# Two-layer graph attention with a residual layer norm: loads, splits and the first weight product reordered, and layer 2's weights transposed from quadrant loads by VectorE

### Which function is being tuned?

```
h = x
for l in (0, 1):
    Wh, Ws = split(h @ W[l], 2, axis=-1)          # 2048x256 each
    a = softmax(Wh @ Ws.T, axis=-1) * adj          # 2048x2048
    h = leaky_relu(a @ Wh + h, 0.01)
out = layernorm(x + h, axis=-1)
```

### Which lines change?

The loads are W[0] in two halves, x in parts of 4, 4 and 8 tiles, the first half of W[1], adj tile 0, W[1] once more as four loads that put 32x32 blocks in place, then adj tile 1. TensorE's warm-up is 6 (then 3) matmuls of 512 columns on a zeroed tile in place of 12 (then 6) transposes of the identity. The first M is made in parts, its high x high products ahead of the transposes of x. `project(0, 0)` and `project(0, 1)` move ahead of one pair of transposes each, and a projection waits for the keys of each of its halves by itself. W[1] is no longer transposed on TensorE: VectorE transposes the 32x32 blocks in two instructions among the `store_y`, and its rounding and rest move behind `wh` part 3. On GpSimd one addition is put one split later at the end of layer 1.

```diff
-    X_PARTS = [(0, 2), (2, 6), (6, 10), (10, T)]
-    WARM_UP, STAY_WARM = 12, 6
+    X_PARTS = [(0, 4), (4, 8), (8, T)]
+    WARM_UP, STAY_WARM = 6, 3
+    w1_dram = W[1].rearrange("(n r) (j q c) -> q r j n c", r=BLK, q=A, c=BLK)
...
-        def wT_bank(l, h):
-            return pv[:, h, :] if l == 0 else scores[:, 2 + h, :]
-
-        m_bank = [scores[:, 0, :], tp[:, 0, :]]
+        def wT_raw(l, h):
+            return pv[:, h, :] if l == 0 else moved[:, 1, 2 + h, :]
+
+        m_halves = [scores[:, 0:2, 0:D], tp[:, 0, :].rearrange("p (k i) -> p k i", k=K)]
...
+            load_w(0, 0)
+            load_w(0, 1)
             load_x(0)
-            load_w(0)
             load_x(1)
             load_x(2)
-            load_x(3)
-            load_w(1)
+            load_w(1, 0)
             load_adj(0, 0)
+            for q in range(A):
+                sp.dma_start(moved[q * BLK:(q + 1) * BLK, 1, 0:2, :].rearrange("r h (m n c) -> r (h m) n c", m=K, c=BLK),
+                             w1_dram[q]).then_inc(w1_quads_loaded, 16)
             load_adj(1, 1)
...
                     split_probsT(l, T - 2, 0)
                     split_probsT(l, T - 2, 1)
+                    split_probsT(l, T - 2, 2)
                     add_x(l, T - 3, 1)
-                    split_probsT(l, T - 2, 2)
                     split_probsT(l, T - 2, 3)
...
+            def transpose_w1(h):
+                dve.wait_ge(w1_quads_loaded, 16 * A)
+                nc.vector.transpose(wT_raw(1, h), moved[:, 1, h, :]).then_inc(w1_blocks_ready, 1)
...
+            nc.vector.memset(wh[:, 0, :].bitcast(F32), 0.0).then_inc(zeros_ready, 1)
             wT_rest(0, 0)
             wT_rest(0, 1)
+            keys_rest(0, 0)
             keys_rest(0, 1)
             m_rest(0)
+            wh_rest(0, 0)
             keys_rest(0, 2)
+            wh_rest(0, 1)
             keys_rest(0, 3)
-            wh_rest(0, 0)
-            wh_rest(0, 1)
             store_y(0, 0)
             keys_rest(0, 4)
             keys_rest(0, 5)
             wh_rest(0, 2)
-            wT_rest(1, 0)
-            wT_rest(1, 1)
             keys_rest(0, 6)
             keys_rest(0, 7)
             store_y(0, 1)
+            transpose_w1(0)
             store_y(0, 2)
+            transpose_w1(1)
             store_y(0, 3)
             for l in range(L):
                 last = l == L - 1
                 wh_rest(l, 3)
+                if l == 0:
+                    wT_rest(1, 0)
+                    wT_rest(1, 1)
...
             def transpose_w(l):
-                pe.wait_ge(w_loaded[l], 16)
                 for h in range(2):
+                    pe.wait_ge(w_loaded[2 * l + h], 16)
...
+            def m_products(l, k, a, b, first=False, final=False):
+
+                for m in range(K):
+                    mm = nc.tensor.matmul(m_halves[l][:, k, :], a[:, m, k * P:(k + 1) * P], b[:, m, :],
+                                          start=first and m == 0, stop=final and m == K - 1)
+                return mm
+
+            def first_m_high():
+
+                pe.wait_ge(wT_hi_ready, 2)
+                (a_hi, _), (b_hi, _) = wT(0, 0), wT(0, 1)
                 for k in range(K):
+                    m_products(0, k, a_hi, b_hi, first=True)
...
-                pe.wait_ge(keys_split, l * U + 4 * h + 2 * f + 2)
                 pe.wait_ge(wa_split, l + 1)
...
                 for i in range(2):
+                    pe.wait_ge(keys_split, l * U + 4 * h + 2 * f + i + 1)
...
-                if l == 0 and n == 1:
-                    pe.wait_ge(wT_split, 2 * L)
...
+            def warm():
+                nc.tensor.matmul(tp[:, 0, :], wh[:, 0, 0:P], wh[:, 0, :], start=True, stop=True)
+
+            pe.wait_ge(zeros_ready, 1)
+            for _ in range(WARM_UP):
+                warm()
             pe.wait_ge(consts_ready, 2)
-            for _ in range(WARM_UP):
-                nc.tensor.transpose(tp[:, 0, 0:P], ident[:], ident[:])
-            transpose_x(0, 0)
             transpose_w(0)
             for _ in range(STAY_WARM):
-                nc.tensor.transpose(tp[:, 1, 0:P], ident[:], ident[:])
+                warm()
+            first_m_high()
+            transpose_x(0, 0)
             transpose_x(0, 1)
-            make_m(0)
+            first_m_low()
+            project(0, 0)
             transpose_x(0, 2)
+            project(0, 1)
             transpose_x(0, 3)
-            project(0, 0)
-            project(0, 1)
             queries(0, 0)
             transpose_x(0, 4)
             transpose_x(0, 5)
             project(0, 2)
-            transpose_w(1)
             transpose_x(0, 6)
             transpose_x(0, 7)
             queries(0, 1)
...
                 if l == 0:
-                    make_m(1)
+                    second_m()
```

More of the change, by code:

```diff
@@ L93, in gat_resnorm_kernel @@
         normed = sb("normed", [P, 2, D])
-        w_loaded = [sem(f"w_loaded{l}") for l in range(L)]
+        w_loaded = [sem(f"w_loaded{i}") for i in range(2 * L - 1)]
         x_loaded = [sem(f"x_loaded{i}") for i in range(len(X_PARTS))]
@@ L99, in gat_resnorm_kernel @@
         out_stored = [sem("out_stored0"), sem("out_stored1")]
+        zeros_ready = sem("zeros_ready")
         consts_ready = sem("consts_ready")
@@ L103, in gat_resnorm_kernel @@
         wT_ready = sem("wT_ready")
+        w1_quads_loaded = sem("w1_quads_loaded")
+        w1_blocks_ready = sem("w1_blocks_ready")
         wT_hi_ready = sem("wT_hi_ready")
@@ L195, in load_x, with load_w @@
                 sp.dma_start(x_all[:, 0, part, :], x_dram[:, part, :]).then_inc(x_loaded[i], 16)
-            def load_w(l):
-                sp.dma_start(w_raw[:, l, :, :], w_dram[l]).then_inc(w_loaded[l], 16)
+            def load_w(l, h):
+                half = slice(h * D, (h + 1) * D)
+                sp.dma_start(w_raw[:, l, :, half], w_dram[l][:, :, half]).then_inc(w_loaded[2 * l + h], 16)
             def load_adj(t, b):
@@ L208, in move_quadrants @@
                         sp.wait_ge(probsT_ready, C * (g - 1))
+                    if c == 0 and isinstance(s, int) and g == 1:
+                        sp.wait_ge(wT_split, 2 * L)
                     for a in range(A - 1):
@@ L216, in store_out @@
                 sp.dma_start(out_dram[t], normed[:, b, :]).then_inc(out_stored[b], 16)
+            load_w(0, 0)
+            load_w(0, 1)
             load_x(0)
-            load_w(0)
             load_x(1)
             load_x(2)
-            load_x(3)
-            load_w(1)
+            load_w(1, 0)
             load_adj(0, 0)
+            for q in range(A):
+                sp.dma_start(moved[q * BLK:(q + 1) * BLK, 1, 0:2, :].rearrange("r h (m n c) -> r (h m) n c", m=K, c=BLK),
+                             w1_dram[q]).then_inc(w1_quads_loaded, 16)
             load_adj(1, 1)
-            sp.wait_ge(wT_ready, 4)
+            sp.wait_ge(wT_ready, 2)
             sp.wait_ge(wa_split, L)
@@ L262, in split_wa @@
             def split_wa(l):
-                pool.wait_ge(w_loaded[l], 16)
+                pool.wait_ge(w_loaded[2 * l], 16)
                 nc.gpsimd.tensor_copy(wa_hi[:, l, :, :], w_raw[:, l, :, 0:D]).then_inc(wa_hi_ready, 1)
@@ L367, in wT_round @@
             def wT_round(l, h):
-                act.wait_ge(wT_ready, 2 * l + h + 1)
+                if l == 0:
+                    act.wait_ge(wT_ready, h + 1)
+                else:
+                    act.wait_ge(w1_blocks_ready, h + 1)
                 hi, _ = wT(l, h)
-                nc.scalar.copy(hi, by_k(wT_bank(l, h))).then_inc(wT_hi_ready, 1)
+                nc.scalar.copy(hi, by_k(wT_raw(l, h))).then_inc(wT_hi_ready, 1)
             def m_round(l):
                 act.wait_ge(m_ready, l + 1)
-                nc.scalar.copy(m_hi[:, l, :, :], by_k(m_bank[l])).then_inc(m_hi_ready, 1)
+                nc.scalar.copy(m_hi[:, l, :, :], m_halves[l]).then_inc(m_hi_ready, 1)
             def keys_round(l, u):
@@ L449, in move_last_quadrants @@
                 if isinstance(s, int) and g == 0:
-                    act.wait_ge(wT_ready, 2 * L)
+                    act.wait_ge(wT_ready, 2)
                     act.wait_ge(wa_split, L)
+                if isinstance(s, int) and g == 1:
+                    act.wait_ge(wT_split, 2 * L)
                 for c in range(C):
@@ L476, in step @@
                         move_last_quadrants(l, s, b)
-            keys_round(0, 0)
             wT_round(0, 0)
             wT_round(0, 1)
+            keys_round(0, 0)
             keys_round(0, 1)
             m_round(0)
+            wh_round(0, 0)
             keys_round(0, 2)
+            wh_round(0, 1)
             keys_round(0, 3)
-            wh_round(0, 0)
-            wh_round(0, 1)
             store_y(0, 0)
@@ L490, in _ @@
             wh_round(0, 2)
-            wT_round(1, 0)
-            wT_round(1, 1)
             keys_round(0, 6)
@@ L501, in _ @@
                 wh_round(l, 3)
+                if l == 0:
+                    wT_round(1, 0)
+                    wT_round(1, 1)
```

(42 more changed lines are left out.)

### What does the profiler show before the change?

The page is one execution under the profiler, slowest core; times in us unless marked ns, Lnnn a source line. Parts: engine busy times, 40 slices in busy tenths (PEclk is TensorE's granted clock), DMA queues, the critical chain, the costliest instruction groups (busy, mean ns, idle before and its releaser), DMA issues.

```text
span 425.8 us, 8256 instructions
## 1 busy us (share of the span) xinstructions
PE 416.0 (98%) x2234; PEld 360.4 (85%) x2234; DVE 331.2 (78%) x626; ACT 213.8 (50%) x507; POOL 236.7 (56%) x273
## 2 busy tenths in 40 slices
PE   7999999999999999999999999999999999999994
PEld 6888888888888888888889888888888888888894
DVE  2635898888888888888554579988898989898865
ACT  3523656545454545555434355654645555555560
POOL 2100167656565666665551005886777777777672
PEclk9999999999999999999999999999999999999999
DMA  8501677666666666665420067866866676666401
GB/s 275 219 0 39 197 218 211 192 187 201 198 189 197 188 193 188 189 197 161 125 95 0 8 196 212 238 198 186 227 197 210 193 210 187 213 186 214 144 12 38
DMA packets 33399, 71.62 MB, mean 168 GB/s; under 512 B 8800, under 2 KB 12896, under 8 KB 29280
## 3 DMA queue, kind: packets, MB, share of 16 engines
q1 hardware_dynamic: 27424, 63.20, 49.0%
q10 hardware_dynamic: 5952, 8.13, 7.4%
HBM read 36.70 MB, written 2.10 MB: 91 GB/s over the span
## 4 chain that ended last, share of the span: by engine, by line
PE 88%; POOL 3%; DVE 3%; issue 2%; DMA 1%; ACT 1%; ACTq 0%; SPq 0%; POOLq 0%; DVEq 0%
PE pv L931 25%; PE scores L897 13%; PE scores L898 13%; PE scores L899 13%; PE pv L943 13%; POOL probsT_lo L280 2%; PE scores L875 2%; PE scores L877 2%; PE scores L876 2%; DMA x_all<-in_x_dram 1%; PE pv L856 1%; PE pv L857 1%; PE pv L855 1%; PE tp L837 1%; DVE bank_max L579 1%
## 5 line engine op out<-in xcount | busy, mean ns | idle before, releaser
L280 POOL TENSOR_TENSOR probsT_lo<-probsT,probsT_hi 128x512 fp32r<-128x512 f32 x124 | 161.3, 1328 | 8.3 <-ACT probsT_hi L422 4.2
L441 ACT ACTIVATE scores<-scores,neg_max 128x512 f32<-128x512 f32 x128 | 84.5, 660 | 99.0 <-DVE neg_max L584 99.0
L931 PE MATMUL pv<-wh,probsT_hi 128*128 128x512 f32 x496 | 117.8, 390 | 0.0
L931 PEld LDWEIGHTS pv<-wh,probsT_hi 128*128 128x128 f32 x496 | 92.9, 188 | 19.2
L272 POOL TENSOR_TENSOR yT_lo<-yT,yT_hi 128x256 fp32r<-128x256 f32 x32 | 23.8, 743 | 140.9 <-ACT yT_hi L403 140.9
L601 DVE TENSOR_TENSOR probs<-scores,adj_sb 128x512 f32<-128x512 f32 x128 | 82.4, 684 | 25.1 <-ACT scores L441 24.8
L579 DVE TENSOR_REDUCE bank_max<-scores 128x1 f32<-128x512 f32 x128 | 86.8, 686 | 18.7 <-PE scores L899 17.0
L897 PE MATMUL scores<-keys_hi,yT_hi 128*128 128x512 f32 x256 | 100.2, 391 | 0.3 <-DVE probs L601 0.3
L898 PE MATMUL scores<-keys_lo,yT_hi 128*128 128x512 f32 x256 | 99.9, 390 | 0.0
L899 PE MATMUL scores<-keys_hi,yT_lo 128*128 128x512 f32 x256 | 99.6, 389 | 0.0
L618 DVE STREAM_TRANSPOSE probsT<-moved 128x512 f32<-128x512 f32 x124 | 77.0, 678 | 0.1
(11 more groups left out here) (85 smaller groups left out, 365.9 us busy)
## 6 DMA issues: line engine op xcount, KB each, us to landing
adj_sb<-in_adj_dram SPq DMA_DIRECT2D x32, 1024.0 KB, 5.2
moved<-probs SPq DMA_DIRECT2D x372, 64.0 KB, 2.0
moved<-probs ACTq DMA_DIRECT2D x124, 64.0 KB, 2.7
out_dram<-normed SPq DMA_DIRECT2D x16, 128.0 KB, 4.9
moved<-in_L_gnn_W_stack_dram SPq DMA_DIRECT2D x2, 512.0 KB, 6.8
x_all<-in_x_dram SPq DMA_DIRECT2D x2, 512.0 KB, 6.5
x_all<-in_x_dram SPq DMA_DIRECT2D x1, 768.0 KB, 8.6
x_all<-in_x_dram SPq DMA_DIRECT2D x1, 256.0 KB, 3.4
```

The source lines that it names most:

```text
L280: nc.gpsimd.tensor_tensor(probsT_lo[:, j, :], probsT[:, j, :], probsT_hi[:, j, :].bitcast(F32), ALU.subtract).then_inc(probsT_split, 1)
L441: nc.scalar.activation(scores[:, c, :], scores[:, c, :], ACT.Exp, bias=neg_max[:, b:b + 1], accum_out=bank_sum[:, b, c:c + 1]).then_inc(ex ...
L931: mm = nc.tensor.matmul(pv[:, b, :], hi, wh[:, m, :], start=m == 0, stop=False)
```

### What were the times without the change?

| what | value |
|---|---|
| median of 3 runs | 428.0 us (427.63 to 428.02) |
| profiled execution | 427.6 us |
| its span | 425.8 us |
| TensorE busy in the span | 416.0 us (98%) |
| VectorE / ScalarE / GpSimd busy | 331.2 / 213.8 / 236.7 us |
| granted clock of TensorE | 0.998 of full speed |
| TensorE's share of the chain that ended last | 88% |

### Did it help?

New time over old: 0.995, so faster.

The changed kernel takes 425.81 us (median of 8, 425.26 to 427.22) against 427.87 us (427.13 to 428.43) of the kernel before. The ratio is 0.995, with a 95% interval of 0.9939 to 0.996: 2.06 us less. The profiled execution took 425.95 us, its span 423.9 us, 1.9 us less than before.

What follows compares the result with a forecast made beforehand. TensorE, busy 416.0 of 425.8 us, was taken to bound the kernel. Savings of 0.95 (transposes) + 0.94 (wait) + 1.0 (earlier x transposes) = 2.9 us gave 425.1 us, 8 times in 10 between 424.0 and 426.7.

Steps and rivals of the forecast that it cites:

- The two halves of it: Before the second queries, TensorE loses layer 2's eight weight transposes, 0.95 us, and its wait for those weights' rests, 0.94 us.
- The first transposes of x about 1.0 us sooner: At start-up, 1.0 MB loaded instead of 1.25 lets TensorE's x transposes start at about 6.8 us instead of 7.83.
- the forecast sum: Up to the second part of the queries: 0.95 + 0.94 + 1.0 = 2.9 us saved.
- VectorE's added work is hidden: Two block transposes, about 0.7 us each, fit where VectorE idles 2.0 us before each copy of the queries.
- The rounding and rests of these weights: Moved, W[1]'s rounding and rests delay the first row maxima by about 1 us, absorbed by scores arriving every 1.36 us.
- The swap on GpSimd is worth nothing measurable: At the end of layer 1, putting one GpSimd addition a split later gains nothing measurable.
- What the start-up saves reaches the end nearly whole: Once the tiles run TensorE hardly waits, so start-up savings or losses reach the kernel's end nearly whole.
- The feared stall: Block loads landing after 29 us hold VectorE's query copies; first scores wait some 4 us, time near 429; slower: chance 0.06.

### Why was the prediction right, and which of its terms were not?

**The main cause.** Layer 2's weights left TensorE. With this part of the change alone the kernel took 425.79 us, against 425.81 with the whole change and 427.93 before; with everything but this part it took 427.45. Alone the part is thus worth 2.14 us, on top of the rest 1.64. TensorE is busy 98% of the time, so an instruction taken off it, or a wait of its own taken away, shortens the whole.

**The two halves of it: right in sum.** The forecast took 0.95 us for the eight transposes and 0.94 for TensorE's wait for the rests of the transposed weights, from the rows of the kernel before. Between the first and the second queries the trace went from 7.92 to 5.95 us, 1.97 less, where the forecast's two terms make 1.89. Putting eight idle transposes back, without a wait, lengthened the stretch by 0.88 us and the time by 0.71; putting the real ones back with their wait cost another 0.93 us of the time and 1.19 us of the stretch. So in the stretch the transposes were a little cheaper than forecast, and the wait dearer by 0.25 us.

**The first transposes of x about 1.0 us sooner: the step that failed.** It was read from the bytes that the queue has to move before them, 1.0 MB in place of 1.25, as if x were all that they wait for, and with the first weight product done before x landed. By its own rows the step was too large as well: 1.0 MB had moved at 5.2 us and 1.25 at 6.0, which is 0.8 us and a start near 7.0, not 6.8. They started at 7.56 us instead of 6.8, with 7.83 before, and the first queries 0.11 us sooner. Nothing waited for x there: the first of its three loads, issued at 1.75, landed in 5.2 us, at about 6.9. TensorE was busy with what the new order puts ahead. The eight weight transposes took 1.91 us where the eight x transposes behind them took 1.03, so TensorE still ran at half its speed: 0.43 us for 512 columns is 1.2 GHz, and 0.23 later on is near 2.4. The three matmuls that keep it warm took until 7.09, and the first weight product until 7.56. The granted clock in the profile's stretches reads 1.00 in every microsecond from 1 to 9 us, in both kernels, so only the spacing of the instructions shows this. In five traces with the new start-up the first queries began at 12.88, 13.38, 13.41, 13.68 and 14.02 us, 13.47 in the mean, in two with the old one at 13.11 and 13.52, and with the new loads and order but the old warm-up at 12.83; sometimes x was what TensorE waited for (0.6 us in one), sometimes TensorE itself. All that the change does besides the weights of layer 2 was measured at 0.45 us, 427.45 against 427.90, at the edge of what the runs resolve, and the swap on GpSimd below is 0.4 us of it by the traces; so, as an estimate from these two, next to nothing is left for the new start-up. The denser warm-up was no part of the forecast sum, and rightly not: it did not bring full speed sooner.

**VectorE's added work is hidden: right.** Two block transposes of 0.70 us left it idle for 1.41 us before the next copies. The rounding and rests of these weights, moved to where the first row maxima begin, cost nothing either: the changed kernel was 2.08 us ahead at the second queries and 2.10 us when the maxima of tile 0 were done.

**The swap on GpSimd is worth nothing measurable: wrong in the trace, by 0.4 us.** The swap puts one addition of x behind the third split of the attention tile (its rounded part and rest). The addition waits for ScalarE, and this split, which TensorE needs, stood behind it. With the split ahead TensorE's stretch between two groups of transposes fell from 6.85 to 6.44 us. From tile 5 of layer 1 to the first tile of layer 2 each of five traces with the swap gains 0.39 or 0.40 us on the kernel before, and neither of two without it does. The medians of 425.73 us without the swap and 425.81 with it do not show this; executions of the changed kernel lie up to 2 us apart.

**What the start-up saves reaches the end nearly whole: wrong, by 0.6 us in the profiled execution.** Of the 2.10 us that the changed kernel was ahead at tile 0 it had 1.47 left at tile 5, when ScalarE's issues of four moves took 4.18 us instead of 2.79 and held up the work behind them. In six traces of other forms of this kernel the lead is unchanged in the four whose issues take up to 3.55 us, and shrunk by 0.38 and 0.44 us in the two at 3.93 and 3.99. No run varied the issues by themselves, so the cause is read from the traces, and what draws them out is open.

**The ledger.** In the profiled execution: 0.11 for the start-up, 1.97 for the weights of layer 2, 0.02 up to tile 0, less 0.63, plus 0.4 between the layers, makes 1.87; the spans differ by 1.9 and the medians by 2.06. The forecast had 2.9. Its time of 425.1 was 0.7 too low, within its range, and its direction was right; it was carried by the part that was sound. That the loss of 0.63 and the gain of 0.4, both outside the sum, nearly cancelled was luck.

**The feared stall did not come.** The forecast's other way had the block loads, in pieces of 128 bytes, run at less than 35 GB/s and land after 29 us. The changed kernel's DMA rate in slices of 1 us, from 0 to 40 us:

```profile
GB/s 0 16 286 235 172 368 369 302 294 377 385 441 418 290 132 90 89 169 106 174 410 401 0 0 0 0 0 0 0 0 0 0 0 0 0 0 0 0 113 92
```

From 14 to 18 us, when they made up most of what moved, it was 89 to 169 GB/s, against 290 to 441 from 5 to 14 us. They had landed at 19.5 us, before VectorE needed them at 23.01. SyncE's queue came to issue adj tile 1 only at 16.55 us. The Trainium skill, in "DMA: Bandwidth & Descriptors", section "Specifications", puts the smallest transfer at line rate at 512 bytes; the trace agrees, at about a quarter to a half of the rate before.

### What carries over to other kernels?

Where one engine is busy 98% of the time, count what leaves that engine and which of its own waits ends with it; the sum of the two could be read from two rows to within 0.1 us. A start-up sum must take every rival for the start of an instruction, the slow clock of TensorE and the instructions put ahead of it as well as the bytes in the queue, and it is worth little until several executions have been seen, since landings and the clock move it by a microsecond. On an in-order engine look at what stands behind an instruction that waits: a reordering of two GpSimd instructions was worth 0.4 us in the traces, where by the medians the new order of loads and first products and all else beside layer 2's weights came to 0.45 with it.

### What did the runs show of the hardware?

The moment at which TensorE's spacing halves, from 0.43 us for 512 columns or 0.21 for 128 to 0.23 and 0.11, moves between executions of kernels that all start as early. With transposes of the identity the step came at 4.5, 4.7 and 5.4 us, with matmuls of 512 columns at 5.3, 5.3, 6.5, 7.0 and 7.0, on zeros or on ones. Denser matmuls did not bring it forward; whether they put it off, or these eight executions fell so by chance, is open.

Loads in 128-byte pieces cost the queue that issues them. SyncE's timeline of the changed kernel:

```profile
3.36 2.06 SPq L205 DMA_DIRECT2D moved<-in_L_gnn_W_stack_dram  x1
5.46 0.81 SPq L208 DMA_DIRECT2D adj_sb<-in_adj_dram  x1
6.31 10.20 SPq L235 DMA_DIRECT2D moved<-in_L_gnn_W_stack_dram  x4
16.55 1.62 SPq L208 DMA_DIRECT2D adj_sb<-in_adj_dram  x1
```

Four loads of 128 KB took 10.20 us to issue, where the first two halves of W[0], 256 KB each, took 0.96 us together. A load that stands behind such loads is issued that much later; here it was only adj tile 1, issued at 16.55 us, which VectorE first reads at about 47 us.
